# The first head pair copied from the staging tile on two queues, fewer bridging products, the slots' table built in eight groups, and GpSimd's numbering held until all tiles are matched

**Trace summary.** The page is one execution under the profiler, slowest core; times in us unless marked ns, Lnnn a source line. Parts: engine busy times, 40 slices in busy tenths (PEclk is TensorE's granted clock), DMA queues, the critical chain, the costliest instruction groups (busy, mean ns, idle before and its releaser), DMA issues.

```text
span 893.9 us, 20077 instructions
## 1 busy us (share of the span) xinstructions
PE 848.0 (95%) x6629; PEld 469.0 (52%) x6629; DVE 747.4 (84%) x1381; ACT 692.1 (77%) x1525; POOL 480.0 (54%) x678
## 2 busy tenths in 40 slices
PE   7988767799999999999999999999999999999997
PEld 6754222245555565555555565555555565555542
DVE  6589999878888878888888878888888878888844
ACT  3553454668888888888888888888888888888896
POOL 8141045024666656766657566666666656666530
PEclk8997686999999999999999999999999999999999
DMA  5876050022343323334333333333334333332216
GB/s 148 186 227 209 4 124 14 13 69 64 84 82 87 80 67 69 69 92 87 82 91 90 79 77 86 71 78 80 75 74 96 85 82 88 81 88 55 53 18 187
DMA packets 86199, 78.02 MB, mean 87 GB/s; under 512 B 11416, under 2 KB 75680, under 8 KB 86064
## 3 DMA queue, kind: packets, MB, share of 16 engines
q1 hardware_dynamic: 72416, 66.49, 26.9%
q0 software_dynamic: 12672, 9.59, 8.1%
q10 hardware_dynamic: 1008, 0.66, 0.3%
HBM read 56.65 MB, written 21.69 MB: 88 GB/s over the span
## 4 chain that ended last, share of the span: by engine, by line
PE 82%; DVE 15%; issue 1%; ACT 1%; DMA 1%; DVEq 0%; ACTq 0%
PE ps L1115 26%; PE ps L1100 24%; PE ps L1090 9%; DVE maxima L894 9%; PE ps L1157 8%; PE ps L1145 5%; PE ps L1128 2%; PE ps L1001 2%; DVE xnT L876 1%; PE ps L1006 1%; PE ps L1173 1%; PE ps L1012 1%; PE ps L1122 1%; PE ps L1150 1%; PE ps L1046 1%
## 5 line engine op out<-in xcount | busy, mean ns | idle before, releaser
L894 DVE TENSOR_REDUCE maxima<-ps 128x1 f32<-128x512 f32 x1024 | 636.6, 683 | 92.3 <-PE ps L1100 81.8
L606 ACT ACTIVATE probs<-ps 128x512 f32<-128x512 f32 x1024 | 550.2, 606 | 129.2 <-PE ps L1090 119.7
L1100 PE MATMUL ps<-qk 64*128 64x512 f32 x1024 | 384.5, 468 | 33.0 <-DVE maxima L894 32.3
L1090 PE MATMUL ps<-qk 64*128 64x512 f32 x1024 | 395.1, 458 | 0.0
L1100 PEld LDWEIGHTS ps<-qk 64*128 64x128 f32 x1024 | 188.6, 190 | 188.4 <-DVE maxima L894 148.5
L1115 PE MATMUL ps<-probs,v_all 128*9 128x512 f32 x2048 | 274.2, 608 | 1.7 <-ACT o_sb L612 1.1
L1157 PE MATMUL ps<-xg_T,gu_w 64*128 64x128 f32 x1152 | 188.9, 284 | 0.0
L1090 PEld LDWEIGHTS ps<-qk 64*128 64x128 f32 x1024 | 175.5, 188 | 10.9 <-ACT probs L606 7.5
L501 POOL DMA_INDIRECT acc<-result,idx x72 | 119.3, 1657 | 110.6 <-issue 102.7
L1157 PEld LDWEIGHTS ps<-xg_T,gu_w 64*128 64x128 f32 x1152 | 160.0, 186 | 24.6 <-PE ps L1157 2.5
L487 POOL TENSOR_TENSOR gxu<-gu 128x256 f32<-128x256 f32 x72 | 53.2, 739 | 95.5 <-ACT gu L647 93.6
(11 more groups left out here) (150 smaller groups left out, 609.0 us busy)
## 6 DMA issues: line engine op xcount, KB each, us to landing
gu_w<-L_ffn_w_gate SPq DMA_DIRECT2D x72, 128.0 KB
gu_w<-L_ffn_w_up SPq DMA_DIRECT2D x72, 128.0 KB
dn_w<-L_ffn_w_down SPq DMA_DIRECT2D x72, 128.0 KB
qk<-q_parts SPq DMA_DIRECT2D x126, 64.0 KB
qk<-k_parts SPq DMA_DIRECT2D x126, 64.0 KB
k_parts<-stage SPq DMA_DIRECT2D x23, 256.0 KB, 3.4
q_parts<-stage SPq DMA_DIRECT2D x16, 256.0 KB, 3.5
rows<-x_sb SPq DMA_DIRECT2D x1, 2112.0 KB, 9.6
```

Of the source, the lines that this page charges most:

```text
L606: act.activation(probs[:, u % NPB, q, h, :], ps[:, BANK_OF[job], :], ACT.Exp).then_inc(s_read, 1)
L894: dve.tensor_reduce(maxima[:, p % 2, qt, h, k:k + 1], ps[:, x_bank(i), :], AX.X, ALU.max, negate=True).then_inc(x_read, 1)
L1090: pe.matmul(ps[:, bank, :], t[r, 1, kt * P:(kt + 1) * P], t[r, 0, q * CH:(q + 1) * CH], start=True, stop=True).then_inc(s_filled, 1)
L1100: pe.matmul(ps[:, bank, :], t[r, 0, qt * P:(qt + 1) * P], t[r, 1, k * CH:(k + 1) * CH], start=True, stop=True).then_inc(x_filled, 1)
```

**Starting point.**

| what | value |
|---|---|
| time, median of 3 | 892.02 us (891.56 to 895.89) |
| the profiled execution, its time | 895.68 us |
| the profiled execution, its span | 893.9 us |
| TensorE busy | 848.0 us, 95% |
| VectorE busy | 747.4 us, 84% |
| ScalarE busy | 692.1 us, 77% |
| GpSimd busy | 480.0 us, 54% |
| 10 to 20 us: TensorE, VectorE, ScalarE busy; granted clock | 7.77, 6.99, 3.48 us; 0.66 |
| 30 to 40 us | 8.98, 2.49, 6.72 us; 1.00 |
| 40 to 50 us | 10.00, 7.73, 7.59 us; 1.00 |
| 60 to 70 us | 7.51, 9.72, 2.54 us; 0.82 |
| 100 to 110 us | 7.15, 9.66, 4.47 us; 0.84 |
| 140 to 150 us | 7.92, 9.06, 3.88 us; 0.50 |
| 200 to 240 us | 39.48, 35.44, 34.17 us; 1.00 |

**Reference program.**

```python
xn = layernorm(x)
q, k, v = (split_heads(xn @ W + b) for W, b in ((Wq, bq), (Wk, bk), (Wv, bv)))   # 16 heads of 8
attn = softmax(q @ k.T / sqrt(8)) @ v
logits = xn @ router_w.T                       # 8 experts
vals, idx = top_k(logits, 2); g = sigmoid(vals); g = g / (g.sum(-1) + 1e-10)
ffn = sum over e of g_e * ((silu(xn @ w_gate[e]) * (xn @ w_up[e])) @ w_down[e])
out = x + attn @ Wo + bo + ffn
```

**Patch.** The first pair's `qk` tile is no longer loaded from DRAM but copied out of the staging tile by 16 smaller transfers on SyncE's and ScalarE's queues; the stores to DRAM come after them on SyncE's queue. The staging tile's layout is changed so that a copy's two source rows lie at an even distance. The third chunk's projections move from ahead of the first maximum to the slots among the maxima, all later chunks and the routing follow (routing two units later), and the filling products move to the first three slots. Ahead of the first projections 4 filling products are added, and the bridging products go from 28 to 22. The biases have a semaphore of their own, v of the first two chunks comes after both q and k, and GpSimd clears the three later `qk` tiles only once the first two chunks are split. The tile matches come in units 9 and 10, two in each, the place matches in units 15 to 22; GpSimd's numbering waits for all four tile matches. The slots' table is built in eight groups of 8 products in units 16 to 23, in a bank of the scores' rotation, and ScalarE copies it out.

```diff
-BRIDGE = 28
+GAP = 4
+BRIDGE = 22
...
+COPIES = 16 * 16
...
-CHUNK_AT = {(-LX, 0): [(_job, 2) for _job in ("turn", "lg", "q", "k", "v")]}
-for _c in range(3, NC):
-    for _job, _slot in (("turn", 2 * (_c - 3)), ("lg", 2 * (_c - 3) + 1), ("q", 3 * (_c - 2)), ("k", 3 * (_c - 2) + 1), ("v", 3 * (_c - 2) + 2)):
+CHUNK_AT = {}
+for _c in REST:
+    for _job, _slot in (("turn", 2 * _c - 1), ("lg", 2 * _c), ("q", 3 * _c - 1), ("k", 3 * _c), ("v", 3 * _c + 1)):
...
-FILL_AT = [(_slot // 2 - LX, 2 * (_slot % 2)) for _slot in (1, 18, 19, 20, 21)]
+FILL_AT = [(_slot // 2 - LX, 2 * (_slot % 2)) for _slot in range(3)]
...
-LOGITS_AT = NC - 4 - LX
-ROUTE_AT = {r - 5: r for r in range(12)}
+LOGITS_AT = NC - 1 - LX
+ROUTE_AT = {r - 3: r for r in range(12)}
...
-RANKS_AT = -1
-MATCH_AT = {7 + i: i for i in range(12)}
-IDX_AT = 24
+RANKS_AT = 1
+MATCH_AT = {9: (0, 1), 10: (2, 3)} | {15 + i: (4 + i,) for i in range(8)}
+IDX_AT = range(16, 24)
...
-    for job in (("turn", 0), ("turn", 1), ("q", 0), ("k", 0), ("v", 0), ("q", 1), ("k", 1), ("v", 1)):
+    for job in (("turn", 0), ("turn", 1), ("q", 0), ("k", 0), ("q", 1), ("k", 1), ("v", 0), ("v", 1)):
...
-        if u == IDX_AT:
-            x_no["idx",] = len(x_no)
+        if u == IDX_AT[0]:
+            opened.append(("idx",))
+        if u == IDX_AT[-1]:
+            filled.append(("idx",))
+        if u == IDX_AT[-1] + 1:
+            read.append(("idx",))
...
-        stage = sb("stage", [P, 3, 2, 2, CH])
-        qk_st, hi_st, lo_st = (stage[:, k] for k in range(3))
-        in_tiles = (stage[:, :, :, :, :].rearrange("p k s z t -> p (k s z t)").bitcast(BF16)[:, 0:2 * NT * 2 * TILES]
+        stage = sb("stage", [P, 12, CH])
+        qk_st = stage[:, 0:4, :].rearrange("p (s z) t -> p s z t", s=2)
+        parts = stage[:, 4:12, :].rearrange("p (s z k) t -> p s z k t", s=2, z=2)
+        hi_st, lo_st = (parts[:, :, :, k, :] for k in range(2))
+        in_tiles = (stage[:, :, :].rearrange("p n t -> p (n t)").bitcast(BF16)[:, 0:2 * NT * 2 * TILES]
...
+        idx_two = early[:, 2688 + XW + TILES:2688 + XW + 3 * TILES]
...
+        def loads_done(p):
+            return LOADS * (p // NQ + 1) + (COPIES - LOADS if p % NQ == 0 else 0)
...
+        def copy_part(engine, c, h, n):
...
+            first = 4 + 4 * (c % 2)
+            of = (slice(first, first + 3, 2), slice(first + 1, first + 4, 2), slice(first, first + 4, 3), slice(first + 1, first + 3))[n]
+            engine.dma_start(qk[0][64 * h + D * n:64 * h + D * n + D, :, c * CH:(c + 1) * CH].bitcast(F32),
+                             stage[h * D:(h + 1) * D, of, :]).then_inc(qk_in[0], 16)
...
-                for k in (0, 2) if c != 1 else (0,):
+                for k in (0, 2):
...
-                for h in range(2) if p > 0 else (0,):
+                for h in range(2):
...
+            sp.wait_ge(hi_ready, 2)
+            for h in range(2):
+                copy_part(sp, 0, h, 0)
+            sp.wait_ge(lo_ready, 2)
+            for n in range(1, 4):
+                for h in range(2):
+                    copy_part(sp, 0, h, n)
+            sp.wait_ge(lo_ready, 4)
+            for n in range(2):
+                copy_part(sp, 1, 0, n)
...
-            for s in range(NQ):
+            def pads(s):
...
+            pads(0)
...
+            pool.wait_ge(xn_ready, 2 * TPC)
...
+            pool.wait_ge(zeros_ready, 1)
+            pool.wait_ge(lo_ready, 4)
+            for s in range(1, NQ):
+                pads(s)
...
+                if c < 4:
+                    pool.wait_ge(qk_in[0], COPIES)
...
-                pool.wait_ge(match_step, 2 * k + 2)
+                pool.wait_ge(match_step, 4)
...
-            act.dma_start(bcol[:, 0:1], bq.rearrange("(e a) -> e a", a=1)).then_inc(small_in, 16)
...
+            act.dma_start(bcol[:, 0:1], bq.rearrange("(e a) -> e a", a=1)).then_inc(bias_in, 16)
...
-            take_v(0)
...
+            take_v(0)
...
-            act.dma_start(k_dram[:, 2, :, CH:2 * CH], hi_st[:, 1, 1, :]).then_inc(parts_stored[1], 16)
+            copy_part(act, 1, 1, 0)
+            act.wait_ge(lo_ready, 4)
+            for h, n in ((1, 1), (1, 2), (1, 3), (0, 2), (0, 3)):
+                copy_part(act, 1, h, n)
...
-            act.wait_ge(parts_stored[0], 80)
-            act.wait_ge(parts_stored[1], 80)
-            for a in range(2):
-                r = slice(64 + 16 * a, 64 + 16 * a + 16)
-                act.dma_start(qk[0][r, 0, :].bitcast(F32), q_dram[1, :, :, 0:S].rearrange("k d t -> (k d) t")).then_inc(qk_in[0], 16)
-                act.dma_start(qk[0][r, 1, :].bitcast(F32), k_dram[1, a:a + 2, :, 0:S].rearrange("k d t -> (k d) t")).then_inc(qk_in[0], 16)
...
+                if u == IDX_AT[-1] + 1:
+                    act.wait_ge(s_filled, s_full("idx"))
+                    act.activation(idx_two, ps[:, BANK_OF["idx",], 0:2 * TILES], ACT.Copy).then_inc(s_read, 1)
...
+                if c in (2, 3):
+                    dve.wait_ge(qk_in[0], COPIES)
...
+            dve.wait_ge(bias_in, 16 * 3)
+            dve.tensor_scalar(bcol[:, 3:4], bcol[:, 0:1], SCALE, None, ALU.mult).then_inc(const_step, 1)
...
-            dve.wait_ge(small_in, 16 * 5)
-            dve.tensor_scalar(bcol[:, 3:4], bcol[:, 0:1], SCALE, None, ALU.mult).then_inc(const_step, 1)
...
+            statistics(2)
...
-            statistics(2)
...
+            dve.wait_ge(small_in, 16 * 2)
...
-            def take_idx():
-                i = X_NO["idx",]
-                dve.wait_ge(x_filled, i + 1)
-                two = ps[:, x_bank(i), 0:2 * TILES].rearrange("p (w t) -> p w t", w=2)
-                dve.tensor_copy(idx_f, two[:, 1, :]).then_inc(idx_step, 1)
+            def make_idx():
+                dve.wait_ge(s_read, s_taken("idx"))
+                dve.scalar_tensor_tensor(idx_f, idx_two[:, 0:TILES], float(P), idx_two[:, TILES:2 * TILES], ALU.mult, ALU.add).then_inc(idx_step, 1)
...
-                dve.scalar_tensor_tensor(idx_f, two[:, 0, :], float(P), idx_f, ALU.mult, ALU.add).then_inc(x_read, 1)
-                dve.wait_ge(x_read, i + 1)
...
-                    i = MATCH_AT[u]
-                    if i < 4:
-                        match_tiles(i)
-                    else:
-                        match_places(i - 4)
-                if u == IDX_AT:
-                    take_idx()
+                    for i in MATCH_AT[u]:
+                        if i < 4:
+                            match_tiles(i)
+                        else:
+                            match_places(i - 4)
+                if u == IDX_AT[-1] + 2:
+                    make_idx()
...
-            pe.wait_ge(small_in, 16 * 5)
+            pe.wait_ge(small_in, 16 * 2)
...
+            for _ in range(GAP):
+                pe.matmul(ps[:, 6, 0:P], ident[:, :], ident[:, :], start=True, stop=True)
...
-            project_v(0)
...
+            project_v(0)
...
-            pe.wait_ge(pads_ready, 4 * NQ)
...
-                if i == 1:
-                    pe.wait_ge(lg_ready, 1)
...
-            def slot_rows():
-                bank = x_room(X_NO["idx",])
-                pe.wait_ge(places_ready, 8)
+            def slot_rows(i):
+                bank = s_room("idx") if i == 0 else BANK_OF["idx",]
...
-                for k in range(2):
-                    for n in range(NT):
-                        mm = pe.matmul(ps[:, bank, 0:2 * TILES], at_places[:, k, n, :], in_tiles[:, k, n, :, :].rearrange("p w t -> p (w t)"),
-                                       start=(k == 0 and n == 0), stop=(k == 1 and n == NT - 1))
-                mm.then_inc(x_filled, 1)
+                k = i // 4
+                for n in range(8 * (i % 4), 8 * (i % 4) + 8):
+                    mm = pe.matmul(ps[:, bank, 0:2 * TILES], at_places[:, k, n, :], in_tiles[:, k, n, :, :].rearrange("p w t -> p (w t)"),
+                                   start=(i == 0 and n == 0), stop=(i == 7 and n == NT - 1))
+                if i == 7:
+                    mm.then_inc(s_filled, 1)
...
-                    pe.wait_ge(qk_in[p % NQ], LOADS * (p // NQ + 1))
-                    pe.wait_ge(pads_ready, 4 * NQ + 2 * max(p - NQ + 1, 0))
+                    pe.wait_ge(qk_in[p % NQ], loads_done(p))
+                    pe.wait_ge(pads_ready, 4 * min(p + 1, NQ) + 2 * max(p - NQ + 1, 0))
...
-                if u == IDX_AT:
-                    slot_rows()
+                if u in IDX_AT:
+                    slot_rows(u - IDX_AT[0])
```

More of the change, by code:

```diff
@@ L253, in x_bank @@
             return 4 + i % 3 if i <= last_max else 4
-        x_in, proj_in, small_in, wo_in = sems("x_in", B), sem("proj_in"), sem("small_in"), sem("wo_in")
+        x_in, proj_in, bias_in, small_in, wo_in = sems("x_in", B), sem("proj_in"), sem("bias_in"), sem("small_in"), sem("wo_in")
         ident_step, const_step, before_step = (sem(n) for n in ("ident_step", "const_step", "before_step"))
@@ L357, in load_down @@
```

(38 more changed lines are left out.)

**After the run.** Faster: a run takes 0.92% less time than it did.

The changed kernel takes 885.1 us (median of 5, 883.82 to 886.6) where the kernel before takes 893.76 on the same chip (median of 5): a ratio of 0.9908, 95% interval 0.9884 to 0.9933. The profiled execution has a span of 884.8 us against 893.9. One execution of the kernel with the first pair through DRAM ran in the chip's slower state (1097.81 us); the ratios leave it out, and without it that kernel's median is 892.25 us instead of 892.4.

A forecast was written before the change was run, and what follows sets the result against it. The opening's first 190 us was taken as bound by TensorE, then VectorE, with savings reaching the end. Terms 4.5 + 3 + 3 - 1 = 9.5, less 1 margin: 892.0 - 8.5 = 883.5 us, range 877.5 to 890.

The forecast's parts named there:

- Start, 4 to 5 us kept: Opening: copies start the first maximum about 7 us sooner; third chunk moves among the maxima, routing later; 4.5 us in the sum.
- Contention, 3 us kept: Opening, while GpSimd numbers tiles: VectorE's stretched matches and small operations cost about 5.4 us; holding the numbering keeps 3 us.
- The slots' table, 3 us: 64 matmuls in one 4.0 us TensorE block: cut in eight, they run where VectorE sets the pace, saving 3 us.
- Unused capacity and clock, 1 us each against: Four units between tile and place matches leave VectorE unused capacity, 1 us; lower granted clock in VectorE-bound units, 1 us margin.
- the clock's margin: VectorE-bound units: a margin of 1 us taken off the gain for a lower granted clock.

**Why the prediction was right, and where it was not.**

The prediction was 883.5 us with a range of 877.5 to 890, faster with 0.76; measured were 885.1 us, 8.7 below the kernel before. The forecast gain, 8.5 us, was met, but partly by luck: the opening gave about twice its term, and the stretch behind it, which was to give 4 us more, gave 0.7 us in the profiles.

The main cause of the gain is the earlier opening. The first maximum starts at 29.48 us instead of 35.48, and the split of unit -4 at 59.72 instead of 68.38: 8.7 us, as much as the whole gain, in one profile of each kernel. It needs both of its halves. With the first pair loaded through DRAM again the kernel took 892.4 us, with the third chunk's work ahead of the first maximum again 892.3 us; either undone takes back about 7.2 us. With the copies alone TensorE is still busy with the third chunk; with the chunk moved alone it waits 5.66 us for the loads and its granted clock is 0.66 from 30 to 40 us. The smaller parts of the change in the opening (the filling and bridging products, the order of v, the semaphore of the biases) were not undone one by one.

*Start, 4 to 5 us kept.* The prediction expected the first maximum at 28 to 29 us, 7 us sooner, and part of it given back, since the third chunk's 5.5 us would lie among the maxima. The start was nearly right: 6.0 us sooner in the profile of the changed kernel, 27.07 to 29.48 us in six profiles of the same opening. Nothing was given back: the lead was 8.7 us at unit -4 and 8.4 at unit 4. This term was mis-sized, at 4.5 instead of 8.4 to 8.7. It priced the moved chunk as work added to a full TensorE, whereas with the chunk taken out of the maxima again the way from the first reduction to unit -4 took 32.05 us, not less than the 29.7 with it. It had no term for GpSimd's later clearing of three tiles, which lets the first eight norms run in 2.2 us instead of 3.7; with the clearing put back alone the kernel took 887.4 us, 2.3 more, though the intervals overlap. It named the later routing but gave it no price: between the first reduction and unit -4 VectorE is busy for 22.5 us instead of 26.3. What that is worth alone no run shows.

*Contention, 3 us kept.* This step failed: "Holding the numbering frees the matches, but the maxima's split in unit 12 can still fall into it; I keep 3 us." The matches were freed, but the split did fall into it and paid 5.2 us, where before five operations paid 5.5 together: 0.3 us saved instead of 3. Compared with both undone, numbering released and one match to a unit (878.7 us), hold and pairing together cost about 6 us. With the hold alone undone the kernel took 884.6 us: without the hold, pairing costs 5.9 us. In the profiles 4.1 of it lie between units 4 and 20, where contention is 6.9 us instead of 3.0, since both matches of the second pair meet the numbering. With pairs the hold gains nothing: what it saves in contention comes back as idle time of VectorE, most of it behind the split. Hold and one match to a unit together were not run.

*The slots' table, 3 us.* The size was right against the same kernel with the 64 products in one block again: 889.05 us, 3.9 more, and the stretch from unit 20 to 28 took 3.5 us more. Against the kernel before this stretch is only 1.0 us shorter, as three place matches have moved into it.

*Unused capacity and clock, 1 us each against.* From unit 4 to 20 VectorE was idle for 6.9 us instead of 4.1, and the stretch grew by 1.2 us although three of the eight place matches left it. The prediction named unused capacity and put it too low, at 1 us instead of 2.8. The granted clock over the stretch did not fall, as the clock's margin had it: it was 0.81, before 0.78. The reading that VectorE is busy for 9.4 to 10 of every 10 us from 80 to 160 was also slightly off: it is 9.0 from 90 to 100 and 9.06 from 140 to 150.

So the misses cancelled: about 4 us too little for the start, about 4 us too much for all that lay behind it.

**What to carry to other kernels.**

Where a long operation of GpSimd can meet VectorE, count which operations of VectorE fall inside it in the new order, small ones on the critical path first. Holding GpSimd back chose another victim here each time: the split (885.1 us), a wait of TensorE (886.3), two place matches (884.1), and none of these beat one match to a unit with the numbering released (878.7). Two long operations of VectorE side by side were both caught here, where one to a unit left the second free. A faster transfer pays only if the engine that it releases is free by then: the copies and the moved chunk each lost the gain without the other.

**What the runs showed of the hardware.**

- A VectorE operation with two tensor inputs that meets GpSimd's reading operation waits for its end: 16-element operations issued at 131.70 and 133.65 ended at 133.40 and 137.54, GpSimd's at 133.37 and 137.50. A long one still has its own work to do: in the kernel before, a tile match of 1.35 us issued at 125.38 ended at 127.94, 1.2 us behind GpSimd's at 126.72. In the gap of 0.07 us between GpSimd's two operations a third one of VectorE (0.18 us) passed; a chain of small operations can so pay more than once. It goes both ways: where VectorE's match came between two of GpSimd's operations, the later one took 5.02 us instead of 4.04. The reductions from PSUM were untouched (four in 2.47 us beside GpSimd's operation). The Trainium skill, page "SBUF — State Buffer", section "Who interferes with whom", states that a VectorE instruction with two SBUF inputs contends with a GpSimd instruction that reads SBUF, that the shared port pair is an exclusive lock, that the order of issue decides who blocks, and that reductions stay out of it on trn2. These numbers agree.
- GpSimd's plain fills slowed VectorE's norms, which have one tensor input: eight in 3.7 us beside them, in 2.2 us without. With the numbering's wait alone undone, the split's second operation, also of one tensor input, took 0.97 us instead of 0.18 where a fill started at the same 135.59 us.
- The same program up to unit -4 was profiled in six kernels and reached it between 57.3 and 61.3 us. They differ in when TensorE's clock fell: in the changed kernel's profile its mean was 0.83 from 10 to 20 us, in the earliest (57.3 us) 1.00 throughout to 60 us, and in the latest (61.3 us) 0.74 from 30 to 40 us. A difference below 4 us in one profile's opening is no evidence by itself.
